# Softmax steps of two key tiles by 256 queries, with rotating score banks, in a fused attention and feed-forward kernel

### Which function is being tuned?

```python
xn  = layernorm(x)
q_lat, k_lat, v_lat = per-head latents of xn @ c_attn_w.T      # 32 wide, q and k rotated
q   = q_lat @ wqk_w.T + wqk_b
att = softmax(causal(q @ k_lat.T * 32 ** -0.5))
s   = ((att @ v_lat) @ l2o_w.T + l2o_b) @ cproj_w.T + cproj_b  # attention branch
h   = silu(xn @ wg.T) * (xn @ wu.T)                            # int weights / 127
g   = silu(h @ wd.T)
out = x + s * g
```

### Which lines change?

A step now takes two key tiles (256 keys) by 256 queries. Its scores lie in two pairs of banks out of three rotating pairs (banks 2 to 7), each read by an exponential of its own. The value products and row sums share bank 1. D items all use bank 0, which VectorE copies to a new buffer `Dc`; ScalarE's tanh and the gate product read the copy. The plan puts the products of the step before behind the scores as an entry of its own ("A"), in most D steps after three dense matmuls; at most one dense item ends in a step. CP items of three query quarters may run inside the steps; those of the last quarter follow, over banks 0, 2, 3 and 4. `xT` is loaded in four column parts, each when the last D of its part has been done, and a CP's residual addition is put behind the next CP's first operation.

```diff
-X_STEPS = [(g, j, i) for g in range(4) for j in range(4) for i in range(4 * j + 4)]
+QC = 256
+NJ = T // QC
+X_STEPS = [(g, j, p) for g in range(4) for j in range(NJ) for p in range(j + 1)]
 ...
+        av_at = len(plan)
+        if n >= 1:
+            plan.append(("A", n - 1))
+        owed = min(owed + (7.0 if p < j else 5.6), 14.0)
 ...
+        if q[0] == "CP" and (g < 3 or j < 2 * q[2] + 2 or (j == 2 * q[2] + 2 and p < 2)):
+            continue
 ...
+        left = size[q[0]] - at[0]
+        cost = 0.25 if q[0] == "BO" else 1.0
+        if left * cost <= owed + 1.5:
+            k = left
+        else:
+            k = int(owed)
+        if n >= 1 and q[0] == "D" and k > 3:
+            emit(late, 3)
+            plan.append(plan.pop(av_at))
+            emit(late, k - 3)
+        else:
+            emit(late, k)
+        owed -= k * cost
 ...
+FB = [k % 2 if k < FIRST_X else 0 if k < FIRST_E else (0, 2, 3, 4)[(k - FIRST_E) % 4]
+      for k in range(len(ITEMS))]
 ...
-            for d in range(NCT):
-                sy.dma_start(out=hb_f[:, d * 2048:(d + 1) * 2048],
-                             in_=dram["xT"][d * 128:(d + 1) * 128, :]).then_inc(xt_in[d], 16)
+            for ch in range(4):
+                k = ITEM_NO[("D", 7, ch)]
+                sy.wait_ge(full[FB[k]], FU[k] + 1)
+                for d in range(NCT):
+                    sy.dma_start(out=xt_piece(d, ch),
+                                 in_=two(dram["xT"][d * 128:(d + 1) * 128, ch * 512:(ch + 1) * 512])
+                                 ).then_inc(xt_in[ch], 16)
 ...
             def scores(n):
-                    pe.wait_ge(x_ev, n)
+                    pe.wait_ge(x_ev, 2 * n - 1)
 ...
-                    mm(bank(4 + h)[:, 0:N], kT[hs, g * T + i * 128: g * T + (i + 1) * 128],
-                       qT[hs, g * T + qoff: g * T + qoff + N], True, False)
+                    mm(bk[h][:, 0:256], kT[hs, k0:k0 + 128], qT[hs, qs], True, False)
+                for h in range(4):
+                    hs = slice(32 * h, 32 * h + 32)
+                    if p < j:
+                        mm(bk[h][:, 256:512], kT[hs, k0 + 128:k0 + 256], qT[hs, qs], False, False)
+                    else:
+                        mm(bk[h][:, 256:384], kT[hs, k0 + 128:k0 + 256], qT[hs, qd], False, False)
 ...
             def av(n):
+                for part in range(2):
+                    for a in range(2):
+                        c0 = 128 if p == j and a == 1 else 0
+                        for h in range(4):
+                            col = (4 * g + h) * 32
+                            ins = mm(bank(1)[32 * h:32 * h + 32, part * 256 + c0:part * 256 + 256],
+                                     vS[:, (2 * p + a) * 512 + col:(2 * p + a) * 512 + col + 32]
+                                     if part == 0 else cst("ones"),
+                                     pT[n % 2][:, h * 512 + a * 256:h * 512 + a * 256 + 256 - c0],
+                                     p == 0 and part == 0 and a == 0, p == j and part == 1 and a == 1)
 ...
+            def down_out(d, ch):
+                ve.wait_ge(full[FB[k]], FU[k] + 1)
+                if n >= 1:
+                    ve.wait_ge(gate_v, n)
+                ve.tensor_copy(Dc[:], bank(FB[k])).then_inc(done[FB[k]], 1)
 ...
-                    sc.activation(pT[n % 2][:].rearrange("p (h q) -> p h q", h=4)[:, :, 0:N],
-                                  PS[:, 2048:4096].rearrange("p (h q) -> p h q", h=4)[:, :, 0:N],
-                                  AF.Exp, scale=SCL).then_inc(x_ev, 1)
+                    for hp in range(2):
+                        b = 2 + 2 * ((2 * n + hp) % 3)
+                        sc.wait_ge(x_mm, 2 * n + hp + 1)
+                        sc.activation(pT[n % 2][:, hp * 1024:(hp + 1) * 1024].rearrange(
+                            "p (h q) -> p h q", h=2)[:, :, 0:N],
+                            PS[:, b * 512:(b + 2) * 512].rearrange(
+                                "p (h q) -> p h q", h=2)[:, :, 0:N],
+                            AF.Exp, scale=SCL).then_inc(x_ev, 1)
 ...
+                        sc.wait_ge(done[FB[k]], FU[k] + 1)
                         sc.activation(gS[:, it[1] * T + it[2] * 512: it[1] * T + (it[2] + 1) * 512],
-                                      ps, AF.Tanh, scale=0.5 * S127).then_inc(th_s, 1)
+                                      Dc[:], AF.Tanh, scale=0.5 * S127).then_inc(th_s, 1)
```

More of the change, by code:

```diff
@@ L155, with x_width @@
 M_UNITS = [(t, g, c) for t in range(NT) for g in range(4) for c in range(t // 4 + 1)]
-X_STEPS = [(g, j, i) for g in range(4) for j in range(4) for i in range(4 * j + 4)]
-def x_span(j, i):
-    qoff = max(512 * j, 128 * i)
-    return qoff, 512 * j + 512 - qoff
+QC = 256
+NJ = T // QC
+X_STEPS = [(g, j, p) for g in range(4) for j in range(NJ) for p in range(j + 1)]
+X_NO = {e: n for n, e in enumerate(X_STEPS)}
+def x_width(j, p):
+    return 512 if p < j else 384
 def m_width(t, c):
@@ L250, in _plan @@
     emit([("NT", 3)], 4)
-    mm = sum(size[q[0]] if q[0] != "BO" else 4 for q in late if q[0] != "CP" or q[2] < 2)
-    weight = [x_span(j, i)[1] + 100 for (g, j, i) in X_STEPS]
-    per = mm / sum(weight)
     owed = 0.0
-    for n, (g, j, i) in enumerate(X_STEPS):
+    for n, (g, j, p) in enumerate(X_STEPS):
         plan.append(("X", n))
[L258 to L271, removed]
+        av_at = len(plan)
+        if n >= 1:
+            plan.append(("A", n - 1))
+        owed = min(owed + (7.0 if p < j else 5.6), 14.0)
+        if not late:
+            continue
+        q = late[0]
+        if q[0] == "CP" and (g < 3 or j < 2 * q[2] + 2 or (j == 2 * q[2] + 2 and p < 2)):
+            continue
+        if q[0] in ("CF", "BO") and g < 2 or (g == 2 and j == 0):
+            assert q[0] == "D", q
+        left = size[q[0]] - at[0]
[11 more added lines that the diff above has]
+        owed -= k * cost
+    plan.append(("A", len(X_STEPS) - 1))
     plan.append(("E",))
@@ L278 @@
 ITEM_NO = {it: k for k, it in enumerate(ITEMS)}
+FIRST_X = ITEM_NO[("D", 0, 0)]
+END_AT = PLAN.index(("E",))
+FIRST_E = 1 + max(e[1] for e in PLAN[:END_AT] if e[0] == "f")
+FB = [k % 2 if k < FIRST_X else 0 if k < FIRST_E else (0, 2, 3, 4)[(k - FIRST_E) % 4]
+      for k in range(len(ITEMS))]
+FU = [FB[:k].count(FB[k]) for k in range(len(ITEMS))]
+LAST_1 = max(k for k in range(len(ITEMS)) if FB[k] == 1)
 LAST_MM = {"W": 8, "V": 8, "G": 8, "U": 8, "NT": 4, "D": 24, "CF": 2, "BO": 16, "CP": 4}
@@ L331, in build_nc @@
         ring = alloc("ring", [128, NSLOT * 1024], BF16)
-        Lc = alloc("Lc", [128, 512], F32)
-        Yc = alloc("Yc", [128, 512], F32)
+        Lc = alloc("Lc", [128, QC], F32)
+        Yc = alloc("Yc", [128, QC], F32)
+        Dc = alloc("Dc", [128, 512], F32)
         PS = es.enter_context(nc.psum_tensor("PS", [128, 4096], F32))
@@ L374, in cec, with tmp_f, two @@
             return ce[:, CE[nm][0]:CE[nm][1]]
-        hb_f = hbuf[:].bitcast(F32)
+        hb3 = hbuf[:].rearrange("p (t c) -> p t c", t=NHT)
         def xt_piece(d, ch):
-            return hb_f[:, d * 2048 + ch * 512: d * 2048 + (ch + 1) * 512]
-        tmp_f = [hb_f[:, 16384 + b * 512: 16384 + (b + 1) * 512] for b in range(4)]
+            return hb3[:, 2 * d:2 * d + 2, ch * 512:(ch + 1) * 512].bitcast(F32)
+        def tmp_f(n):
+            b = 16 + 2 * (n % 4)
+            ch = n // 8
+            return hb3[:, b:b + 2, ch * 512:(ch + 1) * 512].bitcast(F32)
+        def two(a):
+            return a.rearrange("p (a b) -> p a b", a=2)
         def wc(g, d):
@@ L395, in build_nc @@
         w_in = [sem("w_in%d" % b) for b in range(NSLOT)]
-        xt_in = [sem("xt_in%d" % b) for b in range(NCT)]
+        xt_in = [sem("xt_in%d" % b) for b in range(4)]
         out_st = sem("out_st")
@@ L409, in build_nc @@
         rope_ev = sem("rope_ev")
-        full = [sem("full0"), sem("full1")]
-        done = [sem("done0"), sem("done1")]
+        full = [sem("full%d" % b) for b in range(5)]
+        done = [sem("done%d" % b) for b in range(5)]
         prod_v = sem("prod_v")
@@ L425, in build_nc @@
         th_s = sem("th_s")
+        gate_v = sem("gate_v")
         bo_v = sem("bo_v")
@@ L430, in build_nc @@
         diag_count = []
-        for (g, j, i) in X_STEPS:
-            diag_count.append((diag_count[-1] if diag_count else 0) + (1 if i >= 4 * j else 0))
+        for (g, j, p) in X_STEPS:
+            diag_count.append((diag_count[-1] if diag_count else 0) + (1 if p == j else 0))
         def xn_count(tiles, b):
@@ L477, in sync_prog @@
                 sy.wait_ge(add_v, n + 1)
-                sy.dma_start(out=out_h[d * 128:(d + 1) * 128, ch * 512:(ch + 1) * 512],
+                sy.dma_start(out=two(out_h[d * 128:(d + 1) * 128, ch * 512:(ch + 1) * 512]),
                              in_=xt_piece(d, ch)).then_inc(out_st, 16)
@@ L514, in gpsimd_prog @@
                     k = e[1]
-                    po.wait_ge(full[k % 2], k // 2 + 1)
+                    po.wait_ge(full[FB[k]], FU[k] + 1)
```

(130 more changed lines are left out.)

37 lines of the change are left out of this document (17 added, 20 removed).

### What did one profiled run look like?

One profiled execution on the slowest core, in us unless ns is written; L12 is line 12 of the kernel. 1 busy time (PEld: TensorE's weight loads), 2 busy tenths in 40 slices (PEclk: granted clock), 3 DMA queues, 4 the chain that ended last, 5 costly groups with the idle time before them and its releaser, 6 DMA issues.

```text
span 1072.6 us, 18330 instructions; the slowest of 8 cores (1068.1 to 1072.6 us)
## 1 busy us (share of the span) xinstructions
PE 933.4 (87%) x6636; PEld 345.9 (32%) x6636; DVE 590.0 (55%) x792; ACT 476.3 (44%) x517; POOL 97.0 (9%) x173
## 2 busy tenths in 40 slices
PE   1257899999999999999999899989998989899765
PEld 0123344444444344433443222222222222222111
DVE  3134354488898999889999631233204220422378
ACT  2157333322222222222222367767676666666420
POOL 2000001000000000000000011021001111100010
PEclk9988899999999999999999899999999995999879
DMA  8789537001122221313122101010110115000854
GB/s 164 172 149 201 82 42 108 11 1 21 21 40 28 32 33 28 40 20 40 23 38 35 25 1 31 1 31 12 20 30 1 31 17 93 2 1 2 269 192 167
DMA packets 41606, 60.54 MB, mean 56 GB/s; under 512 B 19760, under 2 KB 19760, under 8 KB 40496
## 3 DMA queue, kind: packets, MB, share of 16 engines
q0 software_dynamic: 15120, 27.62, 18.6%
q1 hardware_dynamic: 26400, 31.74, 11.0%
HBM read 74.39 MB, written 8.39 MB: 77 GB/s over the span
## 4 chain that ended last, share of the span: by engine, by line
PE 60%; ACT 20%; DMA 6%; issue 6%; DVE 4%; SPq 2%; POOL 2%; ACTq 0%; DVEq 0%; POOLq 0%
PE PS L536 60%; ACT pT L984 18%; DMA hbuf<-xT 2%; POOL pT L529 2%; SPq L455 2%; DVE hbuf L886 1%; DMA hbuf<-wqkv 1%; DMA hbuf<-x 1%; DMA xnT<-hbuf 1%; ACT hbuf L947 1%; DVE mp L830 1%; ACT L940 0%; ACT pT L1005 0%; SPq L473 0%; ACT L1005 0%
## 5 line engine op out<-in xcount | busy, mean ns | idle before, releaser
L536 PE MATMUL PS<-xnT,ring 128*128 128x512 bf16 x1536 | 364.3, 385 | 44.3 <-DMA xnT<-hbuf 35.7
L830 DVE TENSOR_REDUCE mp<-PS 128x2 f32<-128x1024 f32 (+3 forms) x320 | 325.9, 1061 | 46.7 <-PE PS L536 44.3
L984 ACT ACTIVATE pT<-PS 128x2048 bf16<-128x2048 f32 (+3 forms) x160 | 259.4, 1621 | 139.3 <-PE PS L536 139.0
L536 PEld LDWEIGHTS PS<-xnT,ring 128*128 128x128 bf16 x1536 | 141.7, 99 | 219.3 <-issue 78.2
L536 PE MATMUL PS<-hbuf,ring 128*128 128x512 bf16 x768 | 194.2, 386 | 0.0
L861 DVE SCALAR_TENSOR_TENSOR xnT<-xnT,PS 128x512 bf16<-128x512 bf16 x32 | 21.9, 686 | 206.4 <-ACT xnT L1014 206.4
L536 PE MATMUL PS<-qT,kT 32*128 32x512 bf16 (+4 forms) x768 | 97.7, 375 | 41.0 <-DVE hbuf L886 21.8
L1005 ACT ACTIVATE pT<-PS 128x512 bf16<-128x512 f32 x96 | 57.3, 597 | 139.4 <-PE PS L536 139.4
L1008 ACT ACTIVATE pT<-PS 128x512 bf16<-128x512 f32 x96 | 57.2, 596 | 134.8 <-PE PS L536 134.8
L536 PEld LDWEIGHTS PS<-hbuf,ring 128*128 128x128 bf16 x768 | 63.8, 98 | 111.1 <-issue 54.1
L536 PEld LDWEIGHTS PS<-qT,kT 32*128 32x128 bf16 (+1 forms) x768 | 30.4, 93 | 138.0 <-issue 132.0
(11 more groups left out here) (64 smaller groups left out, 534.6 us busy)
## 6 DMA issues: line engine op xcount, KB each, us to landing
hbuf<-x SPq DMA_DIRECT2D x16, 512.0 KB, 6.8
hbuf<-xT SPq DMA_DIRECT2D x8, 1024.0 KB, 16.4
out<-hbuf SPq DMA_DIRECT2D x32, 256.0 KB, 3.0
ring<-wg POOLq DMA_DIRECT2D x24, 256.0 KB, 4.1
ring<-wu POOLq DMA_DIRECT2D x24, 256.0 KB, 4.7
hbuf<-wqkv POOLq DMA_DIRECT2D x24, 256.0 KB, 5.8
ring<-wd POOLq DMA_DIRECT2D x24, 256.0 KB, 4.7
ring<-wcp POOLq DMA_DIRECT2D x8, 256.0 KB, 4.9
```

The source lines that it names most:

```text
L536: return pe.matmul(out, lhsT, rhs, start=start, stop=stop, skip_group_check=True)
L830: ve.tensor_reduce(mp_buf(t, g)[:, 2 * hp:2 * hp + 2, c], pr[:, :, 0:N], AX.X, ALU.max).then_inc(m_v, 1)
L984: sc.activation(pT[n % 2][:].rearrange("p (h q) -> p h q", h=4)[:, :, 0:N], PS[:, 2048:4096].rearrange("p (h q) -> p h q", h=4)[:, :, 0:N] ...
```

### How long did it take before?

| what | value |
|---|---|
| median of 3 runs | 1075.99 us (1075.73 to 1149.92) |
| the profiled execution's own time | 1074.57 us |
| its span, slowest core | 1072.6 us |
| cores of the profiled execution | 1068.1 to 1072.6 us, granted clock 0.961 to 0.966 |
| TensorE busy | 933.4 us (87%) |
| VectorE busy | 590.0 us (55%) |
| ScalarE busy | 476.3 us (44%) |
| TensorE busy, 700 to 800 us | 91.99 us of 100 |
| TensorE busy, 1030 us to the end | 24.09 us of 43 |

### What was predicted before the run?

The prediction took TensorE, about 91% busy from about 605 to 1000 us, as the bound. Its terms, -19 + 3 - 22 - 17 + 9 = -46 us, took 1076 us to 1030 us, range 1000 to 1054 us.

### Did it help?

New time over old: 1.0237, so slower.

The changed kernel is slower: 1.0237 times the time before (95% interval 1.0207 to 1.0267).

A forecast was written before the change was run, and what follows sets the result against it.

The forecast's parts named there:

- The step that failed: Softmax steps, about 605 to 1000 us: most of TensorE's 27.8 us of waits on exponential and mask go, net -19 us.
- about a third: Softmax steps: share of the 27.8 us of waits estimated to return, as all down-projection items share one bank cleared by VectorE.
- The prediction's sentence on a slower outcome: Softmax steps: 256-column groups start like 512-column ones (34 us), 32 down items wait 2 us each (64 us); near 1128 us; slower 0.07.
- smaller groups cost next to nothing: Scores, values and ones in the softmax steps: 256-column groups take 0.12 us; +7 us, some 4 us back, +3 us.
- the transposed input: Load after the last down item: the chain's 22.52 us DMA now comes in four parts under the steps, -22 us.
- the end: Final items after the softmax: eight of 32 remain, 15 us instead of 32.1 us, -17 us.

### Why was the prediction wrong?

The trial runs named in this section leave out the transposition of the normalised input in the first stage; with that alone the kernel before took 1074.4 us and the changed kernel 1099.58 us. Figures called before and after come from the two kernels as they are.

**Main cause.** The change let all down-projection items write one bank, freed by a copy on VectorE. In VectorE's fixed order that copy stands behind the four operations that finish a block of queries, among them a reciprocal of 1.75 us. TensorE waited 45.4 us for the copy, 33.9 us of it in eleven waits of 2.7 to 3.5 us. Behind each of the eleven it ran at half clock for a while, 51 us in all, so its matmuls also took longer. With only the reciprocal and the multiplication moved one step later, the changed kernel took 1045.06 us, 54.5 us less: 26.2 us less waiting on the copy and 30.9 us less busy time of the same matmuls. The harm is a matter of order on VectorE, and it is larger than all that the change gains.

**The step that failed.** The prediction let the waits on the exponential and the mask (27.8 us) go and had "about a third" return as waits on the shared bank, some 9 us. The first part was right: these waits fell to 4.7 us. The second failed: 45.4 us of waits came in place of 9 us, so that the waits, forecast at -19 us, came to -23.1 + 45.4 = +22 us; and the sum had no term for slower matmuls, of which the moved reciprocal gave back 31 us. The "about a third" rested on no row: 9 us over 32 items are 0.3 us an item, less than the copy alone takes (0.69 us). The four operations in front of the copy, which the trace before showed at 512 columns (0.69, 0.75, 3.35 and 0.69 us), were not laid beside the end of an item. The prediction's sentence on a slower outcome did name the reciprocal, but gave it 2 us at all 32 items, where it cost about 3 us at eleven and the clock with it, and joined it to a second cause, smaller groups that start as far apart as the large ones, which did not happen.

**The clock.** Between 625 and 1025 us the granted clock was 0.96 before, 0.91 after, and 0.98 with the reciprocal moved; its two levels are 2.4 and 1.2 GHz. Each long wait was followed by the lower one: six down matmuls took 2.06 us after such a wait and 1.47 us elsewhere. The Trainium skill, page "TensorE: Matmul & The Clock Gate", section "HAM oscillation — how this bites in real kernels", describes this pattern: TensorE waits for data between bursts, and the next burst starts at the lower clock. The trace agrees, with VectorE's copy in the place of the page's DMA. A wait of 3 us therefore cost more than the 3 us here. Not all of the low clock is of this kind: the longest half-clock stretch of each trace (24 us before and after, 17 us with the reciprocal moved) lies at the folding items and has no long wait on the copy ahead of it.

**Right: smaller groups cost next to nothing.** Groups of 256 columns were expected to start about 0.12 us apart, +3 us in all. The values and sums took 120.7 us busy after and 121.7 us before, the scores with the output projection 94.0 and 97.7 us.

**Right in kind: the transposed input.** The prediction took off 22 us for a transfer of 22.52 us that the chain stood on. It is gone from the chain; the four parts arrive under the steps. Its size looks too large: in the trace before, TensorE went on working beside the transfer, and of the 44.7 us from 990 us to the end of the softmax it was idle for 11.9 us and at half clock for 10.2 us. No run measured this part alone.

**Half right: the end.** The prediction had eight of 32 final items follow the softmax, in 15 us instead of 32.1 us. But at most one dense item may end in a step, and the last down item ends in step 126 of the steps 0 to 143, so 16 of the 32 output items were left for the last step and behind it, where the kernel before had 19 behind the softmax. From the end of the last block's normalisation to the end of the kernel it took some 22 us, so 10 us were gained, not 17 us.

**What is left.** With the reciprocal moved, the kernel is 29 us below the kernel before (1074.4 us), not 46 us. The remaining waits on the copy (19.2 us, not 9 us) and the longer end (7 us) are two of the terms, and the transposed input, if it gave less than 22 us, may be another. One more is that the dense matmuls of a step now run in two parts, with switches to score and product matmuls at each end: they are busy for 206.2 us in that run, 194.2 us before. That run's clock is better than before, which offsets part of it. These terms were read from the traces; none was isolated by a run of its own.

With two banks for the dense items and two pairs of score banks, the changed kernel took 1050.1 us: no wait on VectorE's copy, but 28.5 us of waits on the exponentials. With the one bank and the copy put into the kernel before, and nothing else of the change, that kernel took 1146.63 us, 72 us more, with 49.6 us of waits on the copy. Both say the same of the cause: the bank and what stands ahead of its copy, not the new steps.

### What carries over to other kernels?

A buffer that goes from two copies to one puts its consumer on the path, and the consumer's price is not its own duration but everything that stands ahead of it in its engine's order; lay the longest such operation beside the moment at which the buffer must be free. Split a long chain so that only the part that frees the other engine's buffer stays in front, and put the rest (here a reciprocal) behind the copy others wait for. Where such waits leave TensorE idle, look at the granted clock as well as at the waits: the matmuls behind them may lose as much again.

### What was not expected of the hardware?

The clock reacted to single waits of TensorE inside the softmax stage: in the changed kernel waits of 0.2 to 1.15 us on the copy left it at the full level, the eleven of 2.7 to 3.5 us did not. The length of the wait is not the whole of it: with the one bank put into the kernel before, one wait of 1.13 us (at 641 us, 13 us after one of 3.39 us) was followed by half clock as well, and others of 1.13 us were not. Moving the reciprocal behind the copy was worth 30.9 us of busy time for the same matmuls, more than the 26.2 us of waiting on the copy itself.

Splitting the values and sums from groups of 512 columns of four heads into groups of 256 cost no busy time (121.7 us before, 120.7 us after), though the number of these matmuls rose from 1280 to 2304.
